# Final stage of a fused attention and mixture-of-experts kernel: other lags and another order in the slots of three engines

### What does this kernel compute?

```python
def _L0_ffn_ref(x, Wg, W1, b1, W2, b2, ln_g, ln_b, out_g, out_b):
    xn = layer_norm(x, ln_g, ln_b)
    ...
    combined = jnp.einsum('bskd,bsk->bsd', sel, conf)
    return layer_norm(x + combined, out_g, out_b)
...
h = h + _L0_ffn_ref(_layernorm(h, axis=-1), ...)      # 32 images x 273 tokens x 128
```

### Which lines change?

Four lists of stages change: on ScalarE `scale3` follows two images behind; on GpSimd `norm3` comes first in the slot and `gain3` three images behind; VectorE's `output` and SyncE's `store` follow four behind, and SyncE loads four ahead. The kept rows of the first four images are loaded before SyncE waits for the last scattered results.

```diff
@@ SyncE
+            sp.wait_ge(S["kept_h"], 16 * B)
+
+            def load_kept(k, p):
+                sp.dma_start(H3[p], h1_dram[k].rearrange("p (t d) -> p t d", t=NT)).then_inc(S[f"in{p}"], 16)
+            for k in range(4):
+                load_kept(k, k)
             for u in range(UP):
                 sp.wait_ge(S[f"out{u}"], 16 * TH * (TILES // UP))
-            sp.wait_ge(S["kept_h"], 16 * B)
...
-                sp.dma_start(H3[p], h1_dram[k].rearrange("p (t d) -> p t d", t=NT)).then_inc(S[f"in{p}"], 16)
+                if not below(k, 4):
+                    load_kept(k, p)
...
-            slots(sp, B, [(6, load_image), (-2, store)], ring=UE)
+            slots(sp, B, [(4, load_image), (-4, store)], ring=UE)
@@ GpSimd
-            slots(pool, B, [(-2, gain3), (0, norm3)], ring=UE)
+            slots(pool, B, [(0, norm3), (-3, gain3)], ring=UE)
@@ ScalarE
-            slots(act, B, [(0, normed3), (-1, scale3)], ring=UE)
+            slots(act, B, [(0, normed3), (-2, scale3)], ring=UE)
@@ VectorE
-            slots(dve, B, [(3, stats_back), (0, sum3), (-3, output), (0, stats3)], ring=UE)
+            slots(dve, B, [(3, stats_back), (0, sum3), (-4, output), (0, stats3)], ring=UE)
```

### What did one profiled run look like?

How to read it: one execution, slowest core, us unless ns; L and a number is a source line. 1 busy time by engine, 2 the same in 40 slices (tenths; PEclk the granted TensorE clock), 3 DMA queues, 4 the chain that set the end, 5 groups by cost and what they waited for, 6 DMA issues and landing times.

```text
span 1222.6 us, 28860 instructions
## 1 busy us (share of the span) xinstructions
PE 1106.3 (90%) x6698; PEld 930.8 (76%) x6699; DVE 943.2 (77%) x3099; ACT 942.3 (77%) x2816; POOL 885.4 (72%) x1585
## 2 busy tenths in 40 slices
PE   5799999999999999999999999835999999996674
PEld 4688888788888888888888887625999999993221
DVE  2788999999899899989989999825666665663665
ACT  1699999999999999999999999813555555554776
POOL 2225888888888888888888888883666666664776
PEclk8899999999999999999999999957999999998998
DMA  7222333333233333332323322113222222224663
GB/s 290 54 68 72 87 87 85 89 80 86 77 86 87 82 89 82 84 86 78 91 77 89 84 69 48 49 43 100 84 76 86 74 81 82 74 61 133 183 188 97
DMA packets 122443, 110.61 MB, mean 90 GB/s; under 512 B 19396, under 2 KB 112703, under 8 KB 122002
## 3 DMA queue, kind: packets, MB, share of 16 engines
q1 hardware_dynamic: 110656, 85.90, 26.9%
q0 software_dynamic: 11008, 19.06, 4.9%
q10 hardware_dynamic: 722, 5.03, 1.1%
HBM read 51.94 MB, written 30.64 MB: 68 GB/s over the span
## 4 chain that ended last, share of the span: by engine, by line
PE 62%; DVE 15%; POOL 8%; issue 7%; ACT 5%; DMA 2%; DVEq 1%; SPq 0%; POOLq 0%; ACTq 0%
PE PS L1151 14%; PE PS L1169 13%; PE PS L1296 11%; PE PS L1103 7%; DVE turned L866 3%; PE PS L1283 3%; PE PS L1285 3%; PE PS L1284 3%; DVE nmax L854 3%; DVE bst L796 3%; POOL dram_routed L564 2%; ACT E L656 2%; PE PS L1121 2%; ACT w2s L769 2%; PE PS L1271 1%
## 5 line engine op out<-in xcount | busy, mean ns | idle before, releaser
L1169 PE MATMUL PS<-turned,VP 128*128 128x273 f32 x1152 | 317.8, 399 | 11.3 <-ACT oT L674 9.9
L1151 PE MATMUL PS<-kT,qs 128*128 128x273 f32 x1152 | 320.4, 401 | 7.7 <-ACT E L656 5.8
L656 ACT ACTIVATE E<-PS,nmax 128x273 f32<-128x273 f32 x576 | 277.2, 493 | 54.9 <-DVE nmax L854 53.7
L665 ACT ACTIVATE E<-E,rsum 128x273 f32<-128x273 f32 x576 | 272.9, 534 | 0.1
L1169 PEld LDWEIGHTS PS<-turned,VP 128*128 128x128 f32 x1152 | 217.7, 192 | 68.6 <-issue 21.2
L854 DVE TENSOR_REDUCE nmax<-PS 128x2 f32<-128x546 f32 x288 | 205.7, 714 | 59.9 <-PE PS L1151 54.4
L564 POOL DMA_INDIRECT dram_routed<-xr,slu x192 | 194.5, 1013 | 49.4 <-issue 49.4
L1151 PEld LDWEIGHTS PS<-kT,qs 128*128 128x128 f32 x1152 | 200.1, 191 | 37.0 <-ACT E L656 7.1
L866 DVE STREAM_TRANSPOSE turned<-E 128x576 f32<-128x576 f32 x288 | 221.1, 768 | 0.0
L606 POOL DMA_INDIRECT dram_results<-arena,du x152 | 157.2, 1034 | 62.6 <-issue 61.8
L1296 PE MATMUL PS<-w2s,VP 128*128 x1216 | 148.0, 275 | 0.0
(11 more groups left out here) (154 smaller groups left out, 2002.7 us busy)
## 6 DMA issues: line engine op xcount, KB each, us to landing
arena<-in_x SPq DMA_DIRECT2D x32, 588.0 KB, 3.7
spread<-vsb SPq DMA_DIRECT2D x384, 48.0 KB
arena<-dram_routed SPq DMA_DIRECT2D x76, 144.0 KB, 2.4
swapped<-rsn SPq DMA_DIRECT2D x128, 72.0 KB, 2.0
turned<-dram_results SPq DMA_DIRECT2D x32, 196.0 KB
dram_h<-H SPq DMA_DIRECT2D x32, 147.0 KB
w1hl<-dram_h SPq DMA_DIRECT2D x32, 147.0 KB
out<-VP SPq DMA_DIRECT2D x32, 98.0 KB
```

Of the source, the lines that this page charges most:

```text
L656: nc.scalar.activation(E[:, (par * NU + u) % EB, t, 0:N], PS[:, 2 * ((par + u) % 2) + t, 0:N], ACT.Exp, bias=nmax[:, u, t:t + 1], accum_ou ...
L665: last = nc.scalar.activation(rows, rows, ACT.Copy, scale=rsum[:, u, t:t + 1])
L1151: last = mm(PS[:, 2 * ((par + u) % 2) + t, 0:N], qs[:, g, block].rearrange("p a n -> p (a n)"), kT[:, par, 0:N], start=True, stop=True)
L1169: last = mm(PS[:, ACC, 0:N], VP[:, par, m // NB, m % NB, :], TA[:, par, m // NB, m % NB, 0:N], start=(m == 0), stop=(m == 2 * NB - 1))
```

### What were the times without the change?

| | |
|---|---|
| median of 3 runs | 1225.27 us (1224.59 to 1234.1) |
| profiled execution, its own time | 1224.57 us |
| its span | 1222.6 us |
| busy: TensorE, VectorE, ScalarE, GpSimd | 90%, 77%, 77%, 72% of the span |
| mean granted TensorE clock | 0.967 |
| last expert result scattered, first load of the final stage issued | 1110.8 us |
| first sum of the final stage, last output | 1117.71 us, 1218.85 us |

### What happened to the run time?

The kernel now needs 2.1% more time.

| | before | changed |
|---|---|---|
| median | 1226.21 us (1224.59 to 1234.1, 6 runs) | 1253.08 us (1251.27 to 1259.53, 6 runs) |
| profiled execution: span | 1222.6 us | 1249.6 us |
| mean granted TensorE clock | 0.967 | 0.941 |
| first sum of the final stage | 1117.71 us | 1117.00 us |
| output in slot 4, in slot 31 | 1129.95, 1213.30 us | 1127.82, 1239.25 us |

The change makes the kernel slower: ratio 1.0214, 95% interval 1.0187 to 1.0242. The final stage starts as early as before (its first result load is issued at 1111.01 instead of 1110.82 us), so the 27.0 us between the two spans lie in that stage.

What follows compares the result with a forecast made beforehand. The prediction took a 4.14 us one-slot ring through VectorE and GpSimd to bound the final stage: +28.1 us over 27 intervals, about -2 before the first output, -0.4 for earlier loads, +1.7 at the end; about +27, 1252.5 us, range 1244 to 1260.

Steps and rivals of the forecast that it cites:

- a ring over one slot: Final stage: output waits for gain, behind deviation, behind statistics issued after the previous output; 4.14 us a slot, 1.04 more.
- The length of the ring: Final stage, output to next output: 1.63 us to deviation, 1.51 to gain, 0.87 of gain, 0.13 to output; 4.14 us.
- The run-up: Final stage, slots before the first output: they run freely, about -2 us, an estimate.
- two extra gains: End of final stage: four gains instead of two stand behind the last deviation, 2 x 0.87 = +1.7 us.
- The ring's term: Final stage, outputs 0 to 27: 27 intervals at 4.14 us a slot, +28.1 us.
- the three small terms: Final stage: slots before the first output about -2 us, earlier kept-rows loads about -0.4, more gains at the end +1.7.
- ScalarE's ring: Final stage: statistics, deviation, scaling, normalised rows, sum set 3.10 us a slot over two slots; over three it no longer binds.
- The step that failed: Final stage: larger lags do not help, since the position in the slot ties output, gain and deviation.
- The floor without the ring: Final stage, output's wait hidden: GpSimd's work sets some 2.5 us a slot, about 1207 us; chance of over 1% faster 0.05.
- a way upward: Final stage: TensorE, idle more per slot, could get its lower clock and come near 4.1 us a slot too.

### Why was the prediction right, and where it was off?

The main cause: GpSimd's new order closes a ring over one slot. The output waits for a gain, the gain stands on GpSimd behind the deviation of the newest image, that deviation waits for the statistics, and VectorE issues these behind the previous output. A turn takes 4.13 us where a slot took 3.09, and 27 turns make 28.1 us. Swapping GpSimd's two entries alone in the kernel before lengthened the final stage from 104.9 to 135.6 us; swapping them back in the changed kernel shortened it from 132.6 to 82.2 us, 1200.6 us in all. With the gain applied to a third of the elements it took 0.41 instead of 0.86 us, and the slot shrank by the same 0.45 us.

1. The length of the ring. The prediction put it together from four rows of the kernel before: 1.63 us from output to deviation, 1.51 to the gain, 0.87 of gain, 0.13 to the output, 4.14 us. The trace shows 1.63, 1.52, 0.86 and 0.13. This held because the links kept their durations when their neighbours changed: the gain took 866 ns on average before and 864 ns after. That is not so for every operation. With the gain put ahead of the deviation in the changed kernel, VectorE's copy of 98x6 elements falls into the gain and takes 0.50 us instead of 0.14: all 22 copies between 1140 and 1191 us end 0.01 to 0.03 us after the gain into which they fall. The gain itself took 867 ns there. The Trainium skill, GPSIMD Engine Reference, Key points, says that GpSimd shares its SBUF interfaces with VectorE and meets contention with VectorE instructions in a 2-port mode or with two SBUF inputs. By these copies the trace agrees, though in which mode a copy runs no row shows; VectorE's sum and output read one of their two inputs from PSUM and kept their 0.55 us. In the changed kernel the copy runs while GpSimd waits, so the ring's sum was not touched by this.

2. The sum, term by term, between the two profiled executions. From the output in slot 4 to that in slot 31 the kernel before took 83.35 us and the changed one 111.43: +28.08, forecast +28.1. The run-up from the first sum to the output in slot 4: 12.24 against 10.82 us, -1.42, forecast about -2. The first sum came 0.71 us earlier, forecast 0.4. From the output in slot 31 to the last one 5.55 against 6.60 us: +1.05, forecast +1.7. There the size was off, because two extra gains were counted in full, at 0.87 us where they follow each other every 0.82, while the kernel before itself had stood 0.55 us waiting for ScalarE between its last two gains. The sum is +27.0 us; the forecast's terms add up to 27.4, which it called about 27, and the medians differ by 26.9. The ring's term is the mechanism and came out; the three small terms were off by 0.3 to 0.7 us in both directions, and that they nearly cancel is luck.

3. ScalarE's ring. The prediction said that with ScalarE scaling two images behind, the old ring (statistics, deviation, scaling, normalised rows, sum, over two slots) spans three and binds no more. The runs agree in sum: without the new ring a slot took 2.34 us and ScalarE was busy 30.00 of 30 us. The old ring of two slots, 6.2 us, spread over three would give about 2.07 us a slot (an estimate from the kernel before), less than that. That ScalarE's lag alone does it was not tried apart from the other lags.

4. The step that failed: the prediction said that larger lags do not help, since the position in the slot ties output, gain and deviation together. With the output and TensorE's kept rows one image further behind, and GpSimd's order left as it was, the slot fell from 4.13 to 2.45 us and the time to 1210.4 us. What ties them is the difference of the lags: the output four behind asks for the gain that GpSimd, three behind, issues only one slot earlier. With a difference of two, the ring spans two slots.

5. The floor without the ring was put at about 2.5 us a slot and about 1207 us. It is 2.34 us and 1200.6 us, measured with the gain put ahead of the deviation in the changed kernel: between the gain's end and the next deviation step there is no gap, where the prediction had added 0.15 us. ScalarE's work for an image takes 2.33 us as well, so two engines share that floor.

6. TensorE's clock. The prediction named it as a way upward. It did fall, from 1.00 to 0.56 in the stretch from 1130 to 1160 us, that is from 2.4 GHz to a mixture with 1.2 GHz, where TensorE had fewer matmuls for each microsecond, but it cost nothing. From 1160 to 1170 us the clock was 0.50, TensorE had no idle time, and outputs stood 4.13 and 4.14 us apart; from 1180 to 1190 us it was 1.00, TensorE was busy 4.39 of 10 us, and outputs stood 4.14 and 4.13 us apart. No output waited for TensorE. It was close: at the lower level TensorE's work for an image fills a slot of the ring, and by these rows a shorter ring would have met TensorE there, which none of the kernels shows. The busy 91% between 1130 and 1160 us is matmuls made long by the clock, not more work: 43 of them against 60. The Trainium skill, TensorE: Matmul & The Clock Gate, Part 1: The HAM clock gate, says that the gate knows just these two levels on a single busy core. A stretch at 0.56 or 0.70 is then a mixture, and the trace agrees, with single groups of four matmuls at 1.46 us and at 2.77 us.

That the engines run strictly in order carries all of this. On GpSimd the gain had its input ready (ScalarE scales an image right behind its deviation, here about three turns earlier) and still stood behind the deviation of the newest image. The Trainium skill, Perfetto Trace Analysis, Tensor Engine Instruction, says "ACT/DVE/GPSIMD are strict FIFO". The trace agrees: in no slot did the gain start ahead of the deviation, which waited 1.76 us.

### What carries over to other kernels?

Before reordering a slot, write down for each entry which slot of which engine releases it, and add up every closed path: its duration divided by the number of slots that it spans is a floor for the slot. An entry that waits for the newest image (the deviation) makes everything behind it on that engine wait too, so either what others need soon goes ahead of it, or its consumer asks for it one more slot behind. The shares of busy time do not show this: in the slower kernel VectorE, ScalarE and GpSimd were less busy, TensorE looked busier only by its lower clock, and the kernel was one swap away from 1200.6 us.

### What did the runs show of the hardware?

Two executions of the same code can differ by some 10 us before the final stage, and the difference goes with the clock that TensorE was granted near the start of the span. In the kernel before it was 1.00 between 30 and 50 us; in the changed kernel with the gain first it was 0.50 in both stretches of ten, and its first sum of the final stage came at 1127.61 instead of 1117.00 us in the changed kernel, which has the same code up to there. The busy times of the kernel before (columns: stretch, its length, then TensorE's matmuls, its weight loads, VectorE, ScalarE, GpSimd in us with their instructions; TensorE clock, DMA share, GB/s):

```profile
30.00:40.00 10.00, 10.00 (x74) 9.31 (x73) 5.47 (x12) 7.86 (x26) 0.80 (x1) 1.00 0.34 71
40.00:50.00 10.00, 7.84 (x53) 6.55 (x51) 9.93 (x12) 4.91 (x15) 4.39 (x3) 1.00 0.25 75
```

and of the changed kernel with the gain first:

```profile
30.00:40.00 10.00, 10.00 (x36) 8.42 (x35) 2.21 (x6) 4.49 (x14) 0.00 (x0) 0.50 0.31 61
40.00:50.00 10.00, 10.00 (x41) 9.24 (x42) 5.41 (x11) 3.75 (x12) 0.80 (x1) 0.50 0.14 34
```

TensorE is fully busy in both from 30 to 40 us and gets through 74 matmuls in one and 36 in the other. The six profiled executions fall into two groups by this. In four the clock was 0.93 to 1.00 in the two stretches, and VectorE's first step on the fifth image (`H<-PS,small`) came at 98.9 to 100.3 us; in two it was 0.50 or 0.51, and that step came at 107.0 and 109.0 us. So most of the difference has arisen by 110 us. What decides which of the two happens was not tried. For a change worth 10 us this means comparing the changed stage alone as well as the total.

Two operations on different engines can also hold each other up without any wait in the trace. VectorE's copy of 98x6 elements took 0.14 us in the kernel before and in the changed kernel, and 0.50 us where it fell into GpSimd's multiplication by the gain. A row that is longer than elsewhere, and ends with another engine's row, is worth a look.
